# Statistics of the first layer norm moved one stage earlier, and the second stage's steps in another order

## The edit

The statistics of the first layer norm and its reciprocal root are taken in the first stage, by VectorE and GpSimd, four loop turns behind, and kept for all 32 tiles; the second stage only reads them. The residual of the second norm is no longer a normalised tile (VectorE) plus an addition (GpSimd), but two numbers for each token and one two-operation step on VectorE, h * (1 + r) - mean * r. `keep_busy` is gone from TensorE's list. The lists of all engines of the second stage have another order and other distances between tiles. The other parts of the diff, which are cut, drop the old buffers and semaphores and write one small subtraction (`less_best`) in another form.

```diff
+        self.stats1 = sb("l_stats1", [128, 2, 6])
+        self.mv1 = sb("l_meanvar1", [128, NT, 2])
+        self.arg1 = sb("l_arg1", [128, 2])
+        self.r1 = sb("l_rstd1", [128, NT])
+        self.idle = sb("l_idle1", [128, 1])
+        self.power = sb("l_minus_half", [128, 1])
...
+            def stats_1(n):
+                if not here(n):
+                    return
+                dve.wait_ge(s_h, n + 1)
+                nc.vector.bn_stats(lw.stats1[:, n % 2, :], hall[:, n * D:(n + 1) * D]).then_inc(lw.counted, 1)
+
+            def meanvar_1(n):
+                if not here(n):
+                    return
+                dve.wait_ge(lw.counted, n + 1)
+                nc.vector.memset(lw.idle[:, :], 0.0)
+                nc.vector.bn_aggr(lw.mv1[:, n, :], lw.stats1[:, n % 2, :]).then_inc(lw.averaged, 1)
+
+            def arg_1(n):
+
+                if not here(n):
+                    return
+                dve.wait_ge(lw.averaged, n + 1)
+                wait(dve, lw.normal, n - 1)
+                nc.vector.tensor_scalar(lw.arg1[:, n % 2:n % 2 + 1], lw.mv1[:, n, 1:2], 1.0, EPS, ALU.mult, ALU.add)\
+                  .then_inc(lw.argued, 1)
...
-            for c in range(NT + 3):
+            for c in range(NT + 4):
                 pool_q(c - 1, 0)
                 copy_pT(c - 3, 1, 1)
                 invert(c - 2, 0)
+                stats_1(c - 4)
                 pad_q(c - 1, 0)
                 row_max(c - 2, 1, 2)
+                meanvar_1(c - 4)
                 row_max(c - 2, 1, 0)
                 row_max(c - 2, 1, 1)
+                arg_1(c - 4)
                 pool_q(c - 1, 1)
                 pad_q(c - 1, 1)
...
+            def power_1(n):
+                if not here(n):
+                    return
+                if n == 0:
+                    pool.wait_ge(lw.have_power, 1)
+                pool.wait_ge(lw.argued, n + 1)
+                nc.gpsimd.tensor_tensor(lw.r1[:, n:n + 1], lw.arg1[:, n % 2:n % 2 + 1], lw.power[:, :], ALU.pow)\
+                  .then_inc(lw.normal, 1)
+
+            for c in range(NT + 4):
                 normalise(c - 2, 0, 1)
                 rest_of_xa(c)
                 fill_blank(c)
                 normalise(c - 2, 0, 0)
                 normalise(c - 2, 0, 2)
                 normalise(c - 2, 1, 0)
+                power_1(c - 4)
                 normalise(c - 2, 1, 1)
                 normalise(c - 2, 1, 2)
...
-            for c in range(NT + 5):
-                write_rel(c - 1, 1)
+            for c in range(NT + 2):
+                read_rel(c - 2)
                 write_rel(c, 0)
-                read_rel(c - 1)
+                write_rel(c, 1)
...
-            def keep_busy(n):
-
-                if not here(n):
-                    return
-                for m in range(2):
-                    nc.tensor.matmul(psQ[:, m * 128:(m + 1) * 128], lw.before[:, :], lw.ones[:, :],
-                                     start=True, stop=True)
-
-            pe.wait_ge(s_fix, 5)
-            for c in range(NT + 6):
+            pe.wait_ge(s_fix, 6)
+            for c in range(NT + 7):
+                score(c - 1, 0)
+                weigh(c - 5)
+                positions(c - 7)
+                transpose_xn(c)
+                score(c - 1, 1)
+                project_qk(c)
+                transpose_t(c - 6)
+                transpose_first(c - 4)
                 project_out(c - 5)
-                score(c - 1, 0)
-                keep_busy(c - 1)
-                transpose_xn(c)
-                keep_busy(c - 1)
-                transpose_first(c - 4)
-                transpose_t(c - 6)
-                score(c - 1, 1)
+                gates(c - 6)
+                project_v(c)
                 transpose_last(c - 4)
-                keep_busy(c - 1)
-                gates(c - 6)
-                weigh(c - 4)
-                project_qk(c)
-                project_v(c)
-                positions(c - 6)
...
-            act.wait_ge(s_fix, 5)
+            act.wait_ge(s_fix, 6)
             for c in range(NT + 7):
+                copy_pT_last(c - 5)
+                copy_scores(c - 1, 0, 0)
+                gate_exp(c - 7)
+                copy_scores(c - 1, 0, 1)
+                copy_v(c - 1)
+                copy_scores(c - 1, 0, 2)
+                select_first(c - 5)
+                copy_xnT(c)
                 scale_row(c - 6)
-                gate_exp(c - 7)
-                copy_v(c - 1)
-                copy_scores(c - 1, 0, 0)
-                copy_scores(c - 1, 0, 1)
-                copy_scores(c - 1, 0, 2)
-                copy_pT_first(c - 4)
-                copy_xnT(c)
-                copy_tT(c - 6)
-                copy_pT_last(c - 4)
                 copy_scores(c - 1, 1, 0)
                 copy_scores(c - 1, 1, 1)
                 copy_scores(c - 1, 1, 2)
-                select_first(c - 4)
+                pad_q(c, 0)
+                copy_tT(c - 6)
+                copy_k(c)
+                copy_pT_first(c - 4)
+                pad_q(c, 1)
                 exps(c - 3)
-                copy_k(c)
-                pad_q(c, 1)
-                pad_q(c, 0)
...
-            def norm_2(n):
+            def residual_terms(n):
+
                 if not here(n):
                     return
                 dve.wait_ge(s_r2, n + 1)
-                wait(dve, s_hall, n - 1)
-                nc.vector.scalar_tensor_tensor(out=hn[:, n % 2, :], in0=h2[:, n % 2, :], scalar=mv2[:, n % 2, 0:1],
-                                               in1=r2[:, n % 2, 0:1].broadcast_to([128, D]),
-                                               op0=ALU.subtract, op1=ALU.mult).then_inc(s_hn, 1)
+                nc.vector.scalar_tensor_tensor(out=hn[:, n % 2, :], in0=mv2[:, n % 2, 0:2], scalar=r2[:, n % 2, 0:1],
+                                               in1=coef[:, 3, :], op0=ALU.mult, op1=ALU.add).then_inc(s_hn, 1)
+
+            def keep_h(n):
+                if not here(n):
+                    return
+                dve.wait_ge(s_hn, n + 1)
+                nc.vector.tensor_scalar(hall[:, n * D:(n + 1) * D], h2[:, n % 2, :], hn[:, n % 2, 0:1],
+                                        hn[:, n % 2, 1:2], ALU.mult, ALU.subtract).then_inc(s_hall, 1)
...
-            for c in range(NT + 10):
-                arg_1(c - 1)
-                add_h(c - 8)
-                stats_2(c - 8)
-                places(c - 10)
-                meanvar_2(c - 8)
-                norm_1(c - 2)
-                scale_h(c - 8)
-                norm_2(c - 9)
-                arg_2(c - 8)
-                stats_1(c)
-                add_bias(c - 6)
-                row_max(c - 6)
-                best_gates(c - 9)
-                which_gates(c - 9)
-                less_max(c - 6)
-                mark(c - 9)
-                invert_gates(c - 10)
-                less_best(c - 9)
-                mask_of(c - 9)
-                select_heads(c - 7)
-                row_sum(c - 6)
-                meanvar_1(c)
-                invert(c - 6)
-                slots(c - 10)
-                spread_places(c - 9)
+            for c in range(NT + 8):
+                which_gates(c - 8)
+                meanvar_2(c - 7)
+                arg_2(c - 7)
+                mark(c - 8)
+                less_best(c - 8)
+                row_sum(c - 5)
+                mask_of(c - 8)
+                invert(c - 5)
+                scale_h(c - 7)
+                norm_1(c)
+                residual_terms(c - 7)
+                keep_h(c - 8)
+                invert_gates(c - 8)
+                spread_places(c - 8)
+                places(c - 8)
+                slots(c - 8)
+                select_heads(c - 6)
+                add_bias(c - 4)
+                row_max(c - 4)
+                less_max(c - 4)
+                add_h(c - 6)
+                best_gates(c - 7)
+                stats_2(c - 6)
...
+            pool.wait_ge(lw.normal, NT)
...
-            def keep_h(n):
-                if not here(n):
-                    return
-                pool.wait_ge(s_hn, n + 1)
-                nc.gpsimd.tensor_tensor(hall[:, n * D:(n + 1) * D], h2[:, n % 2, :], hn[:, n % 2, :], ALU.add)\
-                  .then_inc(s_hall, 1)
...
-            for c in range(NT + 9):
-                normalise(c - 6)
-                send_row(c - 10, 0)
-                send_row(c - 11, 3)
-                add_count(c - 9)
-                power_1(c)
-                send_row(c - 10, 1)
-                send_row(c - 10, 2)
-                power_2(c - 7)
-                weights(c - 9)
-                keep_h(c - 8)
+            for c in range(NT + 4):
+                add_count(c - 4)
+                send_row(c - 4, 1)
+                power_2(c - 2)
+                send_row(c - 4, 2)
+                normalise(c)
+                send_row(c - 4, 3)
+                weights(c - 3)
+                send_row(c - 3, 0)
```

(46 more changed lines are left out.)

## The computation

```python
def reference(x, ...):
    h = tok(x)                       # qkv projection, q max-pooled by 4 over tokens, 12-head softmax attention, projection
    h = h + attn(layernorm(h))       # 12 heads of 16, 64 tokens a sequence, scores with relative position terms:
                                     #   scores = (q @ k + q @ rel_emb[clip(i - j)]) / sqrt(16); softmax; @ v; @ Wo + bo
    n = layernorm(h)                 # (x - mean) / sqrt(var + 1e-5)
    t = n * rsqrt(mean(n * n) + 1e-5) * scale
    g = t @ gate_w.T + gate_b        # 16 experts, the best 4 of each token, softmax over the 4
    # expert: swiglu(t @ w1 + b1) @ w2 + b2, weighted and summed
    return h + n + moe(t)            # h + (n + experts' sum)
```

## Baseline

| stretch of the span, us | what runs | PE busy | DVE busy | ACT busy | POOL busy | PE clock granted |
|---|---|---|---|---|---|---|
| 440 to 470 | end of the first stage | 28.00 of 30 | 22.50 | 21.57 | 15.53 | 0.99 |
| 470 to 500 | change of stage | 22.30 of 30 | 8.16 | 9.32 | 6.86 | 0.72 |
| 700 to 780 | second stage | 80.00 of 80 | 70.14 | 65.18 | 70.50 | 1.00 |
| 780 to 800 | second stage, last tiles | 14.99 of 20 | 16.42 | 9.03 | 16.96 | 0.67 |
| 800 to 820 | second stage runs out | 14.52 of 20 | 10.17 | 6.92 | 12.21 | 0.50 |

### Profiler output for the unedited kernel

One profiled execution on the slowest core, in us unless ns is written; L12 is line 12 of the kernel. 1 busy time (PEld: TensorE's weight loads), 2 busy tenths in 40 slices (PEclk: granted clock), 3 DMA queues, 4 the chain that ended last, 5 costly groups with the idle time before them and its releaser, 6 DMA issues.

```text
span 1178.9 us, 32567 instructions
## 1 busy us (share of the span) xinstructions
PE 1093.5 (93%) x9444; PEld 938.1 (80%) x9444; DVE 967.2 (82%) x3001; ACT 828.0 (70%) x2606; POOL 678.3 (58%) x998
## 2 busy tenths in 40 slices
PE   5999999999999999799999999986099999999967
PEld 4778887888777887688888888875099999999954
DVE  3888888888888887268999999885789999999944
ACT  3777777777777776378888888864777777777731
POOL 3555565555555555225888888885635454555530
PEclk8999999999999999799999999985599999999979
DMA  6334443344333433265666666651854444444449
GB/s 216 147 146 165 159 171 146 146 149 159 149 146 146 163 146 124 71 159 136 167 171 168 173 163 175 173 137 63 306 127 125 125 124 124 125 126 123 119 184 387
DMA packets 182530, 183.57 MB, mean 156 GB/s; under 512 B 83925, under 2 KB 162343, under 8 KB 177112
## 3 DMA queue, kind: packets, MB, share of 16 engines
q1 hardware_dynamic: 168968, 154.33, 42.4%
q0 software_dynamic: 13392, 27.17, 6.7%
HBM read 73.06 MB, written 108.37 MB: 154 GB/s over the span
## 4 chain that ended last, share of the span: by engine, by line
PE 86%; DMA 3%; POOL 3%; issue 2%; DVE 2%; ACT 1%; SPq 1%; POOLq 0%; DVEq 0%; ACTq 0%
PE p_psA L317 10%; PE p_psT L397 8%; PE p_psS L381 7%; PE p_psO L416 5%; PE l_psS L908 5%; PE l_psQ L989 4%; PE l_psQ L883 3%; PE l_psO L942 3%; PE l_psQ L885 2%; DMA e_w<-expert_out 2%; PE p_psA L356 2%; PE e_psF L1683 2%; POOL slot_rows L1479 2%; PE e_psF L1688 2%; PE e_psF L1685 2%
## 5 line engine op out<-in xcount | busy, mean ns | idle before, releaser
L1918 POOL DMA_INDIRECT expert_out<-e_y,e_target x144 | 138.6, 963 | 139.2 <-ACT e_y L1781 130.4
L690 POOL TENSOR_SCALAR p_p<-p_p,p_inv 128x256 f32<-128x256 f32 x384 | 193.8, 522 | 2.0
L476 ACT ACTIVATE p_p<-p_psS,p_negmax 128x256 f32<-128x256 f32 x384 | 176.5, 472 | 8.4 <-DVE p_negmax L576 8.3
L1479 POOL DMA_INDIRECT slot_rows<-l_row,l_sloti x128 | 149.0, 1164 | 33.6 <-issue 33.0
L576 DVE TENSOR_REDUCE p_negmax<-p_psS 128x2 f32<-128x512 f32 x192 | 123.0, 682 | 24.0 <-PE p_psS L381 23.9
L688 POOL TENSOR_TENSOR p_idle<-p_inv 128x1 f32<-128x1 f32 x64 | 12.5, 195 | 196.3 <-DVE p_inv L584 196.3
L397 PE MATMUL p_psT<-ident,p_p 128*128 128x128 f32 x768 | 109.4, 279 | 1.9 <-ACT p_pT L497 1.9
L497 ACT ACTIVATE p_pT<-p_psT 128x512 f32<-128x512 f32 x128 | 76.7, 599 | 45.0 <-PE p_psT L397 44.9
L397 PEld LDWEIGHTS p_psT<-ident,p_p 128*128 128x128 f32 x768 | 87.3, 141 | 20.4 <-issue 16.7
L1756 ACT ACTIVATE e_x_high<-e_psX 128x256 fp32r<-128x256 f32 x144 | 55.3, 384 | 60.7 <-PE e_psX L1679 56.0
L489 ACT ACTIVATE p_kT<-p_psA,p_bqk 128x512 f32<-128x512 f32 x64 | 43.8, 684 | 75.1 <-PE p_psA L317 75.0
(11 more groups left out here) (220 smaller groups left out, 3739.7 us busy)
## 6 DMA issues: line engine op xcount, KB each, us to landing
slot_rows<-p_blank SPq DMA_DIRECT2D x33, 1568.0 KB, 5.3
rel_scratch<-l_sq SPq DMA_DIRECT2D x64, 384.0 KB
e_row<-slot_rows SPq DMA_DIRECT2D x144, 96.0 KB
l_bias<-rel_scratch SPq DMA_DIRECT2D x128, 96.0 KB
e_w<-expert_out SPq DMA_DIRECT2D x8, 1536.0 KB, 26.9
p_x<-in_xT SPq DMA_DIRECT2D x32, 256.0 KB, 2.9
p_x<-in_xT SPq DMA_DIRECT2D x64, 128.0 KB, 3.1
e_row<-slot_rows SPq DMA_DIRECT2D x144, 34.0 KB
```

The costliest lines, as they stand in the source:

```text
L476: last = nc.scalar.activation(p[:, b, j, :], psS[u][:, g, :], ACT.Exp, bias=negmax[:, b, j:j + 1], scale=1.0, accum_out=total[:, b, j:j + 1])
L690: last = nc.gpsimd.tensor_scalar(p[:, b, j, :], p[:, b, j, :], inv[:, b, j:j + 1], 1.0, ALU.mult, ALU.mult)
L1479: self.nc.gpsimd.indirect_dma_start(self.slots[:, :], bass.IndirectOffsetOnAxis(self.sloti[:, n, j:j + 1], 0), self.row[:, n % KEEP, j, :] ...
L1918: nc.gpsimd.indirect_dma_start(places[:, :], bass.IndirectOffsetOnAxis(target[:, k:k + 1], 0), y[:, k % 4, :], None).then_inc(s_sent[k % 4 ...
```

## Timing with the edit

Slower: a run takes 1.3% more time than it did.

The change made the kernel slower: 1194.05 us (median of 4 runs, 1192.91 to 1195.37) against 1178.5 us (median of 4 runs, 1177.29 to 1179.36), a ratio of 1.0133 with a 95% interval of 1.0116 to 1.0151. The profiled execution took 1192.91 us, with a span of 1191.1 us. Runs that lie over 1.5% above the fastest of their kernel are left out of the ratios.

A forecast was written before the change was run, and what follows sets the result against it. The prediction took TensorE to bound the second stage, with GpSimd just as full and tightest after the change. Its sum was 1178 - 30 (steady gain over 32 tiles) + 5 (given back) = 1153 us, range 1140 to 1170 us.

The forecast's parts named there:

- a steady gain: Second stage: the period falls to 8.6 us, 0.93 us less than now, or 30 us over 32 tiles.
- TensorE sets the pace and without its filler (`keep_busy`) falls to 8.03 us a tile: Second stage: TensorE gives one tile every 9.53 us; dropping keep_busy takes 1.50 us a tile, which leaves 8.03 us.
- GpSimd becomes the tightest at 8.38 us a tile, and waiting makes it 8.6 us: Second stage: GpSimd loses first root and residual addition, 0.57 and 0.58 us, leaving 8.38; some waiting makes the period 8.6 us.
- VectorE loses 1.6 us a tile and falls to some 7.3 us: Second stage: VectorE loses about 1.6 us of statistics a tile and falls to some 7.3 us.
- Five microseconds are given back, by the first stage and by one more turn of the running out: First stage's added VectorE and GpSimd work, plus one more turn of TensorE's list in the running out: 5 us back.
- The way to the other side: Second stage: TensorE gaps lower the clock, tighter hand-overs grow the period to 10 us, 1195 us; slower given 0.10.

## Looking back

### Why the prediction was wrong

A time of 1153 us was forecast, 25 us less than 1178; measured were 1194.05 us, 15.6 us more than before. Two things make up most of the 41 us between forecast and result: a steady gain that did not come, and a slow start of the second stage that the forecast did not price. "Start" is the time from the last tile of the first stage to the first h (sum of attention output and residual input) of the second, and a turn is one pass of TensorE's list.

The main cause is one step of VectorE, the normalised tile, which the new order puts beside GpSimd's normalisation of the probabilities. There it takes 2.21 us instead of 0.40, fills VectorE to 98.11 us of 100 and holds the tiles at 9.30 us. With that step and the two behind it moved down the list, and nothing else, it took 405 ns, the tiles came every 8.69 us, and the kernel took 1176.91 us, as the kernel before. That is 17.1 us for the place of three steps in a list, as much as the measured loss. In the kernel with these steps moved, the 31 tiles between the first and the last h took 26.3 us less than before, and that paid for two costs that the kernel after has as well: a start longer by 16.2 us, and a longer first stage. In the kernel after the 31 tiles took only 9.3 us less, against a start 16.3 us longer and a first stage 4.3 us longer.

- *TensorE sets the pace and without its filler (`keep_busy`) falls to 8.03 us a tile.* Right for the kernel before: with its filler alone taken out, the old order came down from 9.53 to mostly 9.0 to 9.4 us a tile, with VectorE then nearly full (98.87 us of 100). After the change TensorE went from 100.00 to 90.72 us busy of 100 in the steady part, and the chain of waits left it. The term was somewhat small: 90.72 us of 100 at 9.30 us are 8.44 us a tile, and with VectorE's steps moved it was 8.31 us (95.57 us of 100).
- *GpSimd becomes the tightest at 8.38 us a tile, and waiting makes it 8.6 us.* Not in this kernel, as VectorE came first. With VectorE's steps moved, the distance was 8.69 us, close to the forecast, but not by GpSimd: the chain of waits lay on TensorE and ScalarE, and TensorE's 8.31 us and 0.4 us of waiting for ScalarE's copy of v fill the turn. The kernel after had turns of 8.69 us too, around 550 us, while GpSimd was busy for 2.25 us of 10. The number was met there by luck.
- *VectorE loses 1.6 us a tile and falls to some 7.3 us.* This step failed, and it carried the forecast. At a distance of 9.30 us, 98.11 us busy of 100 are 9.12 us a tile. With its steps moved it was 7.44 us (85.59 us of 100 at 8.69 us), so the work was counted rightly and the waiting was not. Of the 1.6 us, 1.0 was the argument of the first root, a step of one column. It was read as work that goes away, and most of it was a wait: the same step took 0.22 us at the start of the stage. In the steady part of the kernel before it ended 0.02 us after GpSimd's normalisation, a two-input step of 768 columns; the normalised tile, with 192 columns, ends 0.22 us after it in the kernel after. So each was held until GpSimd's step was over; with the small one gone, the next one was held, and longer. The Trainium skill, in GPSIMD Engine Reference, section 1, Specifications, says that GpSimd shares its SBUF interfaces with VectorE and that they contend when a VectorE instruction has two SBUF inputs or runs in a two-port mode. The trace agrees for two SBUF inputs: 0.35 us beside an indirect DMA, 2.21 us beside the normalisation. A copy of four columns with one input was held too, for 1.76 us, in the old order without its filler; whether it ran in a two-port mode, no trace shows.
- *Five microseconds are given back, by the first stage and by one more turn of the running out.* That size was right, and the term that was missing is the start of the second stage, which was put at nothing. The first stage was 4.3 us longer and the part behind the last h 0.9 us; the statistics alone cost 5.4 us, when only they were moved (1186.33 against 1180.94 us). The start grew from 43.2 to 59.5 us. Four kernels split this: old order with filler 43.2, without 48.6, new order with filler 55.3, without 59.5. So 11 to 12 us are the new order and 4 to 5 us the missing filler, without which the granted clock was 0.50 from 510 to 530 us instead of 1.00. Against the kernel with the statistics alone moved, whose start was 40.7 us, the order's part is larger still. Of the filler's part little reaches the end: with it back for seven tiles the kernel took 1191.41 us, and the tiles behind the start took 3.0 us longer. Of the order's part, the traces show one turn more before the first h, as the first weighing moved from the fifth turn to the sixth: behind the fourth turn 15.2 us pass instead of 7.4, and the four turns themselves take 38.9 us instead of 30.3. The forecast looked for that turn in the running out. TensorE also waits there for ScalarE; with one such wait gone, by copying v first for four tiles, the start was 56.8 us and the kernel took 1192.41 us. No run moved the weighing back, so how much of the start that would give back stays open.
- *The way to the other side: without filler the clock falls in the steady part and the distance grows to 10 us, 1195 us.* The time was met and the reason was not, which is luck. In the steady part the clock stayed at 1.00 and the distance fell to 9.30 us; the clock fell at the start and, as in the kernel before, in the running out. The Trainium skill, in TensorE: Matmul & The Clock Gate, Part 1, What's actually happening, describes the half rate as the default, which activity releases. This trace shows the two levels, 0.50 and 1.00, and in one respect differs: with v copied first, TensorE was busy without a gap from 500 to 520 us and stayed at 0.50.

### What to carry to other kernels

A step that is long for its size on one engine may be a wait, and taking it away can hand the wait to the next step behind it. Look at what the neighbour engine runs in the same microseconds and at when both end. The steps that kept their time beside GpSimd's normalisation here, 0.22 us each, were a sum with one input and a product with one input in PSUM; a copy with one input did not always keep it. Price the filling of a pipeline apart from its steady turn: a list that is tighter in the steady part can lose more than that at its start. Work moved to a stage with idle time is not free: here 1.3 us of small steps a tile, spread over VectorE and GpSimd, cost 0.17 us each tile (5.4 us for 32).

### What was not expected of the hardware

The holding works in both directions. With VectorE's steps moved, GpSimd's product of 8 columns beside VectorE's two-input steps of 768 columns went from 215 to 788 ns, and its addition of 16 columns from 230 to 686 ns, each ending 0.07 us after VectorE's step:

```profile
645.33 0.95 DVE L1192 TENSOR_TENSOR l_z<-l_sq,l_bias 128x768 f32<-128x768 f32 x1
645.56 0.79 POOL L1410 TENSOR_TENSOR l_row<-l_entry,l_gsum_inverse 128x8 f32<-128x8 f32 x1
```

GpSimd's indirect DMAs fell in the same kernel from a mean of 1234 to 1014 ns. In the kernel after, those that stood beside VectorE's two-input steps of 768 columns took 1.35 and 1.54 us, the others 1.01 to 1.03 us.

TensorE's busy share does not tell its clock. With v copied first it was 10.00, 10.00 and 9.99 us busy of 10 in the three windows from 500 to 530 us, at 0.50, with 50 products in each; with filler products it was 7.91 us busy of 10 at 1.00, with 75.
